# Inverse bursts between the last convolution pieces, and the upper half of the picture moved in two column parts

## The diff under test

The slot of sixteen pieces is cut into runs of 3, 2, 2, 3 and 6 pieces with bursts 0 to 3 between them. Bursts 0 to 4 and 6 now use banks 2, 3, 6 and 7 (banks 4 and 5 hold the sums of the convolution), bursts 5 and 7 use banks 0, 1, 4 and 5, and each waits for the burst that last used its banks. The small sums of the variance move from bank 4 to bank 0. The upper half of a stored sample goes in two parts: columns 130 to 255 after all bursts, without waiting for the convolution, and columns 0 to 129 after it, as before. Each part is reloaded after its own store. Each quarter's `loaded` semaphore counts 48 instead of 32 for every load after the first.

```diff
-        SBANK = [(0, 1, 4, 5) if b % 2 else (2, 3, 6, 7) for b in range(8)]
+        SBANK = [(0, 1, 4, 5) if b in (5, 7) else (2, 3, 6, 7) for b in range(8)]
+        DRAINED = [None, 0, 1, 2, 3, None, 4, 5]
-        ROOT_BURST = 1
+        ROOT_BURST = 3
...
+                sp.wait_ge(x1_dve, N_DVE * n)
+                sp.wait_ge(x1_pool, N_ACT * n)
                 for q in QS:
-                    sp.wait_ge(stored[1][q], 16 * n)
+                    send(q, OUTW, W, right_stored[q])
+                if load:
+                    sp.wait_ge(halo_in, 32 * n)
+                    for q in QS:
+                        sp.wait_ge(right_stored[q], 16 * n)
+                        fetch_part(q, OUTW, W)
+
+                    sp.wait_ge(packed_first, 2 * n)
+                    sp.wait_ge(packed, 7 * n)
+                    sp.wait_ge(erow_in, 32 * n)
+                    for q in QS:
+                        sp.wait_ge(low_stored[q], 16 * n)
+                        fetch(n + 1, 1 - k, 1, q)
+
+                sp.wait_ge(conv_added, 9 * n)
+                send(QS[0], 0, OUTW, left_stored[QS[0]])
+                for i, q in enumerate(QS):
+                    if i < 3:
+                        send(QS[i + 1], 0, OUTW, left_stored[QS[i + 1]])
                     if load:
-                        fetch(n + 1, 1 - k, 1, q)
...
+                        sp.wait_ge(left_stored[q], 16 * n)
+                        fetch_part(q, 0, OUTW)
...
-                    conv_slot(prev, 5)
...
+                over_w(0)
+                over_w(1)
+                conv_run(0, 3)
+                over_h(0)
+                conv_run(3, 5)
+                over_h(1)
+                over_w(2)
+                over_w(3)
+                conv_run(5, 7)
+                over_h(2)
+                pe.wait_ge(t_sb, 4 * n + 3)
+                pe.wait_ge(prods_ready, n + 1)
+                nc.tensor.matmul(bank[0][:, 0:2 * C], ones[0:32, :], prod_sum[:, :, :], start=True, stop=True)
+                nc.tensor.matmul(bank[0][:, 2 * C:3 * C], sel[:, 0:P], ospec[:, 0:C], start=True, stop=True)\
+                    .then_inc(s2_mm, 1)
+                conv_run(7, 10)
+                over_h(3)
+                conv_run(10, 16)
+                for b in range(4, 8):
+                    over_h(b)
...
                 advance(9, "products")
-                conv_adds(5)
                 for b in range(8):
+                    if b == 1:
+                        conv_add_of(5)
+                    elif b == 3:
+                        advance(9, "variance")
+                        conv_add_of(6)
+                    elif b == 4:
+                        advance(1, "over")
+                        conv_add_of(7)
+                        conv_add_of(8)
                     for j in DVE_J[b]:
                         add_x(b, j)
-                        if b > 1:
+                        if b >= 4:
                             advance(2, "over")
```

More of the change, by code:

```diff
@@ L179, in bass_spectral_then_conv @@
         conv_added = sem("conv_added")
-        stored = [[sem(f"stored{t}{q}") for q in range(4)] for t in range(2)]
-        tail_stored = sem("tail_stored")
+        low_stored = [sem(f"low_stored{q}") for q in range(4)]
+        right_stored = [sem(f"right_stored{q}") for q in range(4)]
+        left_stored = [sem(f"left_stored{q}") for q in range(4)]
         act_step = sem("act_step")
@@ L222, in bass_spectral_then_conv @@
         outr = out.rearrange("b (q c) (t p) w -> b t q p c w", q=4, t=2)
-        LOADS = (32, 32, 32, 32)
+        FIRST_LOAD, NEXT_LOAD = 32, 48
         LAST = samples - 1
@@ L278, in turn_over, with send, fetch_part @@
             def turn_over(n, k, load):
-                def send(t, q):
-                    sp.dma_start(outr[n - 1, t, q], img[1 - k][:, t, 8 * q:8 * q + 8, :]).then_inc(stored[t][q], 16)
+                def send(q, w0, w1, done):
+                    sp.dma_start(outr[n - 1, 0, q, :, :, w0:w1], img[1 - k][:, 0, 8 * q:8 * q + 8, w0:w1]).then_inc(done, 16)
+                def fetch_part(q, w0, w1):
+                    sp.dma_start(img[1 - k][:, 0, 8 * q:8 * q + 8, w0:w1], xr[n + 1, 0, q, :, :, w0:w1])\
+                        .then_inc(loaded[1 - k][q], 16)
                 sp.wait_ge(x1_dve, N_DVE * (n - 1) + dve_done(4))
@@ L286, in turn_over @@
                 for q in QS:
-                    send(1, q)
+                    sp.dma_start(outr[n - 1, 1, q], img[1 - k][:, 1, 8 * q:8 * q + 8, :]).then_inc(low_stored[q], 16)
                 if n > 1:
@@ L291, in turn_over @@
                     sp.dma_start(erow[:, i, :], img[1 - k][i:i + 1, 1, :, 0:OUTW]).then_inc(erow_in, 16)
-                sp.wait_ge(packed_first, 2 * n)
-                sp.wait_ge(packed, 7 * n)
-                sp.wait_ge(erow_in, 32 * n)
+                sp.wait_ge(x1_dve, N_DVE * n)
+                sp.wait_ge(x1_pool, N_ACT * n)
                 for q in QS:
-                    sp.wait_ge(stored[1][q], 16 * n)
-                    if load:
-                        fetch(n + 1, 1 - k, 1, q)
[L300 to L317, removed]
+                    send(q, OUTW, W, right_stored[q])
[15 more added lines that the diff above has]
+                        send(QS[i + 1], 0, OUTW, left_stored[QS[i + 1]])
+                    if load:
+                        sp.wait_ge(left_stored[q], 16 * n)
+                        fetch_part(q, 0, OUTW)
                 sp.wait_ge(edge_added, n)
@@ L324, in _ @@
             for q in range(4):
-                sp.wait_ge(stored[0][q], 16 * LAST)
-                sp.wait_ge(stored[1][q], 16 * samples)
-            sp.wait_ge(tail_stored, 128)
+                sp.wait_ge(low_stored[q], 16 * samples)
+                sp.wait_ge(right_stored[q], 16 * samples)
+                sp.wait_ge(left_stored[q], 16 * samples)
             sp.wait_ge(edge_stored, 16 * samples)
@@ L388, in corner_turn, with conv_slot @@
                 last.then_inc(corner_mm, 1)
-            def conv_slot(n, slot):
-                for u, j in pieces_in(slot):
+            def conv_slot(n, slot, first=0, end=None):
+                for u, j in pieces_in(slot)[first:end]:
                     conv_piece(n, u, j)
@@ L402, in step @@
                 for i, q in enumerate(QS):
-                    pe.wait_ge(loaded[k][q], LOADS[q] * (use + 1))
+                    pe.wait_ge(loaded[k][q], FIRST_LOAD + NEXT_LOAD * use)
                     if i > 0 or has_prev:
@@ L483, in over_w, with over_h @@
                     last.then_inc(t_mm, 1)
[L485 to L493, removed]
+                def over_h(b):
+                    a, t = BURSTS[b]
                     if t == 1:
@@ L499, in step @@
                             pe.wait_ge(edge_sb, n)
-                    elif b == 1:
-                        pe.wait_ge(t_sb, 4 * n + 4)
+                    elif b == 5:
                         pe.wait_ge(s2_read, n + 1)
-                    else:
-                        pe.wait_ge(x1_dve, N_DVE * n + dve_done(b - 1))
-                        pe.wait_ge(s_copied, N_ACT * n + act_done(b - 1))
+                        if has_prev:
+                            pe.wait_ge(conv_added, 9 * n)
+                    else:
+                        pe.wait_ge(x1_dve, N_DVE * n + dve_done(DRAINED[b] + 1))
+                        pe.wait_ge(s_copied, N_ACT * n + act_done(DRAINED[b] + 1))
                     for j in range(4):
@@ L508, in step, with conv_run @@
                                          start=True, stop=True).then_inc(s_mm, 1)
-                    if b == 0:
-                        over_w(2)
-                        over_w(3)
+                def conv_run(first, end):
+                    if has_prev:
+                        conv_slot(prev, 5, first, end)
+                over_w(0)
[18 more added lines that the diff above has]
+                    over_h(b)
             setup()
@@ L822, in step @@
                 for i, q in enumerate(QS):
-                    dve.wait_ge(loaded[k][q], LOADS[q] * (use + 1))
+                    dve.wait_ge(loaded[k][q], FIRST_LOAD + NEXT_LOAD * use)
                     for c in range(8 * q, 8 * q + 8):
@@ L916, in s2 @@
                         ins = nc.vector.tensor_tensor_reduce(
-                            out=junk[:, i * C:i * C + C], in0=bank[4][:, C * i:C * i + C], in1=mask_g[:, :],
+                            out=junk[:, i * C:i * C + C], in0=bank[0][:, C * i:C * i + C], in1=mask_g[:, :],
                             scale=1.0, scalar=0.0, op0=ALU.mult, op1=ALU.add, accum_out=col(sc, to))
@@ L973, in advance, with conv_add_of @@
                         stage[0] = next(rest, "over")
+                def conv_add_of(u):
+                    if has_prev:
+                        conv_add(n - 1, 1 - k, u)
                 advance(9, "products")
-                conv_adds(5)
                 for b in range(8):
+                    if b == 1:
+                        conv_add_of(5)
```

(3 more changed lines are left out.)

## The program it belongs to

```python
x = x + spectral(_gn(x), w_real, w_imag)   # fft2, 16x16 modes times weights, ifft2, real part
x = x + conv(_gn(x), weight, bias)         # fft_H = 512, out_h = 256, sh = (512 - 256) // 2 = 128
```

## Baseline

| | before |
|---|---|
| time of the profiled execution | 1306.28 us |
| its span | 1304.4 us |
| TensorE matmul busy | 1041.9 us (80%) |
| VectorE busy | 935.5 us (72%) |
| ScalarE busy | 560.5 us (43%) |
| GpSimd busy | 519.9 us (40%) |
| moved by DMA | 282.90 MB, mean 217 GB/s |
| q1, the queue of the picture | 276128 packets, 67.1% of 16 engines' span |
| L963 VectorE adds of the inverse | x320, mean 743 ns |
| L684 GpSimd adds of the inverse | x192, mean 1271 ns |
| L783 VectorE adds of the convolution | x144, mean 695 ns |

### Profiler output for the unedited kernel

The page is one execution under the profiler, slowest core; times in us unless marked ns, Lnnn a source line. Parts: engine busy times, 40 slices in busy tenths (PEclk is TensorE's granted clock), DMA queues, the critical chain, the costliest instruction groups (busy, mean ns, idle before and its releaser), DMA issues. The chain is left out here.

```text
span 1304.4 us, 29479 instructions
## 1 busy us (share of the span) xinstructions
PE 1041.9 (80%) x12298; PEld 761.3 (58%) x12298; DVE 935.5 (72%) x1992; ACT 560.5 (43%) x922; POOL 519.9 (40%) x503
## 2 busy tenths in 40 slices
PE   3418887969788896969889796988979698887966
PEld 1213764839375583928567492856749284664936
DVE  6887768596776859587785958678595977859541
ACT  1655336253634525263443526344352634435242
POOL 1006336171624517171542708144270815426172
PEclk9657999999999999999999999899999999999978
DMA  9959458494865849496684849468484957847164
GB/s 310 222 127 320 135 161 277 142 332 131 295 226 195 274 126 318 130 316 205 226 276 132 282 144 353 151 223 273 133 285 141 338 170 241 279 142 251 45 218 131
DMA packets 277316, 282.90 MB, mean 217 GB/s; under 512 B 11488, under 2 KB 276672, under 8 KB 276672
## 3 DMA queue, kind: packets, MB, share of 16 engines
q1 hardware_dynamic: 276128, 280.47, 67.1%
q0 software_dynamic: 1056, 0.54, 0.2%
HBM read 145.17 MB, written 134.75 MB: 215 GB/s over the span
## 5 line engine op out<-in xcount | busy, mean ns | idle before, releaser
L371 PE MATMUL bank<-wconv,gn 128*128 128x192 f16 (+2 forms) x5904 | 429.0, 236 | 72.8 <-DVE gn L796 72.8
L371 PEld LDWEIGHTS bank<-wconv,gn 128*128 128x128 f16 x5904 | 416.7, 102 | 79.7 <-DVE gn L796 76.8
L684 POOL TENSOR_TENSOR img<-img,half 128x512 f32<-128x512 f32 x192 | 238.0, 1271 | 310.4 <-ACT half L627 310.4
L827 DVE BATCH_NORM_STATS2 stats<-img 128x6 f32<-128x512 f32 x512 | 307.8, 676 | 0.0
L963 DVE SCALAR_TENSOR_TENSOR img<-bank,nu,img 128x512 f32<-128x512 f32 x320 | 217.3, 743 | 71.0 <-PE bank L507 71.0
L507 PE MATMUL bank<-shared,et 32*128 32x512 f32 x1024 | 170.8, 745 | 66.6 <-DVE img L963 41.2
L783 DVE SCALAR_TENSOR_TENSOR img<-bank,nu,img 128x512 f32<-128x512 f32 x144 | 97.6, 695 | 158.6 <-PE bank L371 156.6
L664 POOL TENSOR_TENSOR gn<-half,gn 128x512 f16<-128x512 f32 x144 | 149.8, 1040 | 79.4 <-ACT gn L559 79.4
L627 ACT ACTIVATE half<-bank,nu 128x512 f32<-128x512 f32 x192 | 124.9, 685 | 117.0 <-PE bank L507 115.9
L657 POOL COPY pk<-img 128x512 f32<-128x512 f32 (+1 forms) x112 | 109.0, 973 | 116.8 <-PE bank L387 116.8
L507 PEld LDWEIGHTS bank<-shared,et 32*128 32x128 f32 x1024 | 54.2, 217 | 163.6 <-DVE img L963 97.4
(11 more groups left out here) (122 smaller groups left out, 973.3 us busy)
## 6 DMA issues: line engine op xcount, KB each, us to landing
img<-in_x_dram SPq DMA_DIRECT2D x128, 1024.0 KB, 8.4
out_dram<-img SPq DMA_DIRECT2D x124, 1024.0 KB, 10.3
img<-in_L_conv_w_real_dram SPq DMA_DIRECT2D x4, 1024.0 KB, 26.8
img<-in_L_conv_w_imag_dram SPq DMA_DIRECT2D x4, 1024.0 KB, 31.4
out_dram<-img SPq DMA_DIRECT2D x4, 520.0 KB, 5.8
out_dram<-img SPq DMA_DIRECT2D x4, 504.0 KB, 7.0
gn<-in_L_conv_w_real_dram SPq DMA_DIRECT2D x1, 1024.0 KB, 4.8
gn<-in_L_conv_w_imag_dram SPq DMA_DIRECT2D x1, 1024.0 KB, 7.5
```

Source lines behind the costliest of these rows:

```text
L371: last = nc.tensor.matmul(conv_ps(u)[:, at:at + (hi - lo) * C], gn[:, gh, j, 2 - a:2 - a + P], wconv[:, wh, a, lo * C:hi * C], start=(j == ...
L684: nc.gpsimd.tensor_tensor(part, part, half[:, copied % 3, :], ALU.add).then_inc(x1_pool, 1)
L827: last = nc.vector.bn_stats(stats[:, c, :], img[k][:, :, c, :])
```

## On the chip

Faster: a run takes 6.3% less time than it did.

The changed kernel takes 1223.63 us, the median of four runs (1221.51 to 1225.78), beside 1306.09 us of the kernel before on the same chip: a ratio of 0.9369, interval 0.9351 to 0.9386, 82 us less. The forecast was 1278 us.

What follows compares the result with a forecast made beforehand. It took convolution, inverse bursts and halo wait as consecutive on a path of about 75 us a sample, with neither TensorE nor VectorE full; 36 us of overlap less 8 us for late reloads gave 1278 us, range 1256 to 1315.

Steps and rivals of the forecast that it cites:

- an overlap of 2.4 us a sample: Last sixteen pieces and inverse bursts: four bursts between pieces end the last add 2.4 us earlier, 36 us over fifteen samples.
- a reload that comes late: Left column part, stored only after the last piece: its reload lands up to 2 us late, charged 0.5 us a sample, 8 us.
- The halo leaves earlier too, so nearly all of the 2.4 us stays: Behind the last add, where the convolution waits for the halo split: the earlier halo keeps nearly all of the 2.4 us.
- The rival of full DMA engines: Picture transfers: twice the packets at half size bring reloads and halo 1.5 us later a sample, 1328 us; slower given 0.18.

## Review

### Why the prediction was wrong

The direction was right and the size was not: 28 us were forecast and 82 us measured. The forecast summed an overlap of 2.4 us a sample over fifteen samples (36 us) and charged 8 us for a reload that comes late. In what follows a piece is one of the convolution's groups of matmuls, a burst one of the inverse's, and the halo split is VectorE's work on two fetched rows, for which the first piece waits.

**The overlap paid somewhat more than forecast.** I had laid the four lower bursts between the last sixteen pieces and summed the adds to 2.4 us a sample; the stretch fell from 30.10 to 27.05 us in the mean. This term was sized 0.65 us short, 10 us in all; it is the smaller part of the miss.

**"The halo leaves earlier too, so nearly all of the 2.4 us stays" is the step that failed.** It took the time from the last add to the first convolution piece as fixed at about 13 us, and the clock of the pieces behind it as given. Neither is. In the kernel before, the last operation of the halo split takes 3.54 us in the mean (0.23 us in the last sample, with GpSimd idle), because GpSimd runs corner operations of 1.0 to 1.1 us back to back and the operation gets its turn only when their chain ends; TensorE waits 4.6 us behind it and comes back at half clock. With one wait added to the kernel before, by which GpSimd stands aside for the halo split, the same work took 1268.75 us instead of 1306.04. So the end of GpSimd's chain, and not data or a free buffer, ended the wait; the added wait cut the chain two operations shorter, and the restart came 2.10 us earlier. I had the 4.57 us of idle in view and read it as the halo's latency, though the split, issued at 657.85, had 1.59 us to run and the pieces started 5.04 us later.

The Trainium skill states the rule for the hold-up, on the page SBUF — State Buffer, in the section Who interferes with whom: a VectorE instruction with two inputs in SBUF contends with a GpSimd instruction that reads SBUF, and the one that comes second is blocked until the first ends. The trace agrees on who is blocked (0.23 us alone, 3.10 us beside GpSimd), and the measurement goes further: the operation waited for three GpSimd operations in a row, not for one.

**The late reload was counted as a cost, and it carries the gain.** I charged 0.5 us a sample for it, and the wait came (1.07 us on VectorE; TensorE 37.7 us in all), but the halo split began 7.6 us after the last add in the mean, beside 7.5 before, so it delayed next to nothing on the path. With the reload made timely, by leaving out the stores ahead of it, the changed kernel took 1306.25 us: the time of the kernel before, with the overlap intact (26.97 us for its stretch). In that kernel the halo operation takes 3.42 us, the pieces restart 13.08 us after the last add and run at the low clock for longer (35.02 us for their stage instead of 32.28). So the overlap alone was worth nothing here; the pieces gave it back. Of the 3.0 us that their stage lost in the median sample, 1.4 us lie right behind the wait and 1.65 us in a second low stretch some 22 us later, ahead of which TensorE was busy for 4.00 of 4 us; why the clock fell there was not found. The late reload delays TensorE's transform (it starts 1.4 us after the last add in the mean instead of 0.1, and takes 3.5 us instead of 1.9) and with it the transposes that feed ScalarE and GpSimd. In the changed kernel the halo operation takes 0.9 us in the mean, and TensorE's idle falls ahead of the transform, so that the low clock falls there and not on the pieces.

**When VectorE got in.** Each of GpSimd's subtractions needs a cast by ScalarE. In the fourteen samples of the changed kernel that waited for the reload, the subtraction next to the halo operation started 0.08 us after its cast had ended, and the halo operation took at most 1.04 us. In its first sample, which waits for no reload, and in all fifteen of the kernel before and of the one with the timely reload, the cast had ended 1.2 to 1.5 us ahead, and the halo operation ended with GpSimd's chain. With TensorE's wait filled, five samples had 0.08 to 0.36 us and a short halo operation, the ten others 0.8 us or more and a held-up one. So VectorE got its turn where GpSimd had caught up with ScalarE, and none where GpSimd's next operations had been released well before; the gap in GpSimd's chain at that place was 0.03 us at most either way. This is seen in the traces of these kernels; no run changed it alone.

**The two parts of the restart, each alone.** In the kernel with the timely reload, a pause of GpSimd until the halo split is done took 50 us off, and filling TensorE's wait with 18 matmuls on unused data 51 us, though the pieces restarted no earlier (13.11 us). They overlap in effect, since a shorter wait also costs less clock, and can't be added. Both are counted from the one timed run of 1306.25 us; in its profile all fifteen samples take 75.0 to 75.2 us.

The page TensorE: Matmul & The Clock Gate of the Trainium skill, in the section HAM oscillation — how this bites in real kernels, describes the second part: a wait between groups of matmuls can make the next group start at the low clock. The trace agrees, with a granted clock of 0.57 behind the wait of 4.57 us and 1.00 behind the filled one.

**The rival of full DMA engines did not come.** It had reloads and halo 1.5 us later in each sample, for 1328 us. 44% more packets, many of about half the size, raised the queue's share from 67.1% to 84.3%, but with the new transfers and the old order of work the time was 1306.72 us, beside 1306.04 of the kernel before.

**The main cause of the measured outcome:** the overlap takes 3.05 us a sample off the bursts, and the reload that the change makes about 1 us late takes the pieces' restart out of GpSimd's chain (2.10 us) and keeps TensorE's clock up when they restart (0.60 us in the mean, 1.35 in the median sample). Without the lateness nothing of the 82 us is left (1306.25 us). Both parts of the change are needed: the new order with the old transfers waits 5.47 us a sample for its reloads and took 1294.13 us.

**What stays open.** The late reload acts in two ways at once: TensorE's wait of about 2.5 us, and the low clock that then falls on its transform (3.5 us instead of 1.9). Which of them lets GpSimd catch up with ScalarE was not separated, nor whether that alone lets VectorE in. Why the first sample ends 3.5 us later was not looked into. And the reload was made timely by leaving out stores, so that run, timed once, had less DMA traffic too; its halo split began 7.8 us after the last add in the median sample, beside 7.7 before and 7.8 after, which speaks against the traffic as the cause, but a run with the traffic kept was not made.

### What to carry to other kernels

Before summing an overlap, look at what the next stage waits for, operation by operation, and compare each duration with the shortest of its kind: an operation of 66 elements that takes 3 us is a wait in disguise. Where VectorE has a short operation with two inputs in SBUF on the critical path, let GpSimd stand aside for it; one wait was worth 37 us here. And ask for each idle stretch of TensorE which work stands right behind it, for that work ran at the low clock here; a late transfer can be cheaper than a timely one if it moves the idle to a place that has slack.

### What the runs showed of the hardware that I had not expected

- A VectorE operation of 0.23 us took 2.5 to 5.2 us beside back-to-back GpSimd operations in fifteen samples of the kernel before, and ended with their chain each time: the restart came 12.90 to 13.23 us after the last add wherever the split had begun.
- 18 matmuls on unused data, 4.05 us of work, made a kernel 51 us faster.
- In the kernel before and in the one with the timely reload the typical sample takes 75.1 us although their stages differ by 3 us in both directions. In the paused kernel before, seven samples take 71.6 to 71.7 us and seven others 74.3 to 76.4, and in the changed kernel eight take 68.1 to 68.5 us: a sample's time followed the clock of its pieces as much as the work that was overlapped.
- The granted clock fell to 0.59 at 688 to 692 us in the kernel with the timely reload, after 4 us in which TensorE was busy for 4.00 us.
- Stores and reloads of 504 and 520 KB instead of 1024 KB raised the time of the packets of the picture's queue by 18% for the same bytes (84.3% of 1222.0 us against 67.1% of 1304.4 us).
